# A vision tower's attention setup: head products one by one, or eight heads at once over a masked block diagonal

## The edit

The query matrices of eight heads (128 rows, 16 for each) are made by three products, those of the remaining four heads (64 rows) by three more, and the key matrices likewise: 12 products for 72. VectorE copies the query matrices out with their scale, and spreads the key matrices over a block diagonal: it multiplies them, repeated along the columns, by a 0/1 mask `own_head` that is 1 where a row belongs to a column's head. Two products with the block diagonal replace the 12 of one head each. The mask (128 x 768 f32, 384 KB) is a new input, loaded ahead of attention's weights, and counted in `attn_in`, on which TensorE and VectorE wait.

```diff
-        mq_t = st0_flat[0:HD, 0:HEADS * 64]...
-        mk_t = st0_flat[0:HD, HEADS * 64:2 * HEADS * 64]...
+        mq_t = st0_flat[:, 0:128].rearrange("p (o c) -> p o c", o=2)
+        mk_diag = st0_flat[:, 128:128 + HEADS * 64]
+        own_head = st0_flat[:, 896:896 + HEADS * 64]
...
-        ATTN = 6
+        ATTN = 7
...
-                             (b_attn, d["b_attn"]), (wa_raw[:, 0, :], d["wa_t"][0:128, :]),
+                             (b_attn, d["b_attn"]), (own_head, d["own_head"]), (wa_raw[:, 0, :], d["wa_t"][0:128, :]),
...
-            for h in range(HEADS):
-                qb = (s_ps[1], 64 * h) if h < 8 else (k1_ps, 64 * (h - 8))
-                kb = (k1_ps, 256 + 64 * h) if h < 4 else (y_ps, 64 * (h - 4))
-                head_t(qb[0][0:HD, qb[1]:qb[1] + 64], h * HD)
-                head_t(kb[0][0:HD, kb[1]:kb[1] + 64], EMB + h * HD)
+            for o, rows in ((0, 128), (1, 64)):
+                head_columns(s_ps[1][0:rows, 64 * o:64 * o + 64], 128 * o, rows)
+                head_columns(k1_ps[0:rows, 64 * o:64 * o + 64], EMB + 128 * o, rows)
...
-            for h in range(HEADS):
-                ab = (g_ps, 64 * h) if h < 8 else (s_ps[0], 64 * (h - 8))
-                ins = mm(ab[0][0:64, ab[1]:ab[1] + 64], mq_t[:, h, :], mk_t[:, h, :])
+            mm(g_ps[0:64, :], mq_t[:, 0, :], mk_diag[:, 0:512])
+            ins = mm(s_ps[0][0:64, 0:256], mq_t[0:64, 1, :], mk_diag[0:64, 512:768])
...
-                step(v.tensor_scalar(mq_t[:, 0:8, :], heads_view(s_ps[1], 0, 8), HD ** -0.5, None, ALU.mult))
-                step(v.tensor_scalar(mq_t[:, 8:12, :], heads_view(k1_ps, 0, 4), HD ** -0.5, None, ALU.mult))
-                step(v.tensor_copy(mk_t[:, 0:4, :], heads_view(k1_ps, 256, 4)))
-                step(v.tensor_copy(mk_t[:, 4:12, :], heads_view(y_ps, 0, 8)))
+                for o, rows in ((0, 128), (1, 64)):
+                    c, n = 512 * o, rows // HD
+                    step(v.tensor_scalar(mq_t[0:rows, o, :], s_ps[1][0:rows, 64 * o:64 * o + 64], HD ** -0.5, None, ALU.mult))
+                    step(v.tensor_tensor(mk_diag[0:rows, c:c + 64 * n].rearrange("p (h c) -> p h c", h=n),
+                                         k1_ps[0:rows, 64 * o:64 * o + 64].unsqueeze(1).broadcast_to([rows, n, 64]),
+                                         own_head[0:rows, c:c + 64 * n].rearrange("p (h c) -> p h c", h=n), ALU.mult))
```

More of the change, by code:

```diff
@@ L289, in vit_tower_kernel @@
         st0_flat = st0[:, :, :].rearrange("p a n -> p (a n)")
-        mq_t = st0_flat[0:HD, 0:HEADS * 64].rearrange("p (h c) -> p h c", h=HEADS)
-        mk_t = st0_flat[0:HD, HEADS * 64:2 * HEADS * 64].rearrange("p (h c) -> p h c", h=HEADS)
-        b_attn = st0_flat[0:1, 2 * HEADS * 64:2 * HEADS * 64 + 3 * EMB]
+        mq_t = st0_flat[:, 0:128].rearrange("p (o c) -> p o c", o=2)
+        mk_diag = st0_flat[:, 128:128 + HEADS * 64]
+        own_head = st0_flat[:, 896:896 + HEADS * 64]
+        b_attn = st0_flat[0:1, 1664:1664 + 3 * EMB]
         setup16 = gelu32[0:64, :, :].rearrange("p a n -> p (a n)").bitcast(F16)
@@ L713, in _, with head_columns @@
             pe.wait_ge(setup_v, 8)
[L715 to L718, removed]
-            for h in range(HEADS):
-                qb = (s_ps[1], 64 * h) if h < 8 else (k1_ps, 64 * (h - 8))
-                kb = (k1_ps, 256 + 64 * h) if h < 4 else (y_ps, 64 * (h - 4))
-                head_t(qb[0][0:HD, qb[1]:qb[1] + 64], h * HD)
-                head_t(kb[0][0:HD, kb[1]:kb[1] + 64], EMB + h * HD)
+            def head_columns(o, col, rows):
+                mm(o, wa_raw[:, 0, col:col + rows], cct[:, 0, :], stop=False)
+                mm(o, wa_raw[0:64, 1, col:col + rows], cct[0:64, 1, :], start=False, stop=False)
+                return mm(o, b_attn[0:1, col:col + rows], bias_row[0:1, :], start=False)
+            for o, rows in ((0, 128), (1, 64)):
+                head_columns(s_ps[1][0:rows, 64 * o:64 * o + 64], 128 * o, rows)
+                head_columns(k1_ps[0:rows, 64 * o:64 * o + 64], EMB + 128 * o, rows)
             mm(f_ps[1][0:64, 0:NCH], cct[:, 0, :], cct[:, 0, 0:NCH], stop=False)
@@ L1003, in _ @@
                                mask_k0[0:K1, 0:K1].unsqueeze(1).broadcast_to([K1, 4, K1])))
-            def heads_view(ps, c, n):
-                return ps[0:HD, c:c + 64 * n].rearrange("p (h c) -> p h c", h=n)
             def make_head_matrices():
                 dve.wait_ge(setup_p, 2)
-                step(v.tensor_scalar(mq_t[:, 0:8, :], heads_view(s_ps[1], 0, 8), HD ** -0.5, None, ALU.mult))
-                step(v.tensor_scalar(mq_t[:, 8:12, :], heads_view(k1_ps, 0, 4), HD ** -0.5, None, ALU.mult))
-                step(v.tensor_copy(mk_t[:, 0:4, :], heads_view(k1_ps, 256, 4)))
-                step(v.tensor_copy(mk_t[:, 4:12, :], heads_view(y_ps, 0, 8)))
+                for o, rows in ((0, 128), (1, 64)):
[4 more added lines that the diff above has]
+                                         own_head[0:rows, c:c + 64 * n].rearrange("p (h c) -> p h c", h=n), ALU.mult))
                 split_rows(mv_stack[:, :], f_ps[0][0:64, 0:EMB], setup16[:, 0:EMB])
@@ L1258 @@
     ones_pad[0] = ones_pad[32] = 1
+    own_head = np.zeros((128, HEADS * 64), f)
+    for h in range(HEADS):
+        own_head[h % 8 * HD:h % 8 * HD + HD, h * 64:h * 64 + 64] = 1
     arrays = {
@@ L1261 @@
         "mask_k0": np.concatenate([causal, causal], 1),
-        "neg_lo": -((rows // 32) % 2).astype(f)[:, None], "spread": spread, "bias_row": bias_row, "ones_pad": ones_pad,
+        "neg_lo": -((rows // 32) % 2).astype(f)[:, None], "spread": spread, "own_head": own_head, "bias_row": bias_row, "ones_pad": ones_pad,
         "x": lay(np.asarray(x).reshape(NIMG, NCH, SIDE, PATCH, SIDE, PATCH).transpose(0, 2, 4, 1, 3, 5)).reshape(
```

## The program it belongs to

```python
pooled = x.reshape(Bb, Cc, n, K, n, K).sum(axis=(3, 5))
h = einsum('bcij,ce->bije', pooled, channel_weights)
qkv = layernorm(h) @ W_attn.T + b_attn
att = einsum('bhqd,bhkd->bhqk', q * scale, k)
h = h + where(causal, maximum(att, 0), 0) @ v
h = h + ffn(layernorm(h))
```

## Where the time went without the edit

| what | value |
|---|---|
| median of 3 runs | 1508.53 us (1508.28 to 1508.94) |
| profiled execution, its own time | 1509.63 us |
| its span | 1507.8 us |
| PE busy | 1378.3 us (91%), 17854 instructions |
| DVE / ACT / POOL busy | 1278.2 / 1150.5 / 1089.9 us |
| chain that ended last | PE 51%, DVE 20%, ACT 13%, issue 13% |

### One profiled run, no edit

How to read it: one execution, slowest core, us unless ns; L and a number is a source line. 1 busy time by engine, 2 the same in 40 slices (tenths; PEclk the granted TensorE clock), 3 DMA queues, 4 the chain that set the end, 5 groups by cost and what they waited for, 6 DMA issues and landing times.

```text
span 1507.8 us, 49039 instructions
## 1 busy us (share of the span) xinstructions
PE 1378.3 (91%) x17854; PEld 1050.5 (70%) x17854; DVE 1278.2 (85%) x2751; ACT 1150.5 (76%) x3152; POOL 1089.9 (72%) x1132
## 2 busy tenths in 40 slices
PE   7277999999999999999999999999999999999998
PEld 3145676777777777777777777777777777777687
DVE  3789998999989989989899999999998989987422
ACT  1247888878888888888888888888888888886531
POOL 4466978878878888787887977888878788753410
PEclk9989999999999999999999999999999999999999
DMA  8677776777777777777777777777777767751100
GB/s 314 224 285 253 246 258 218 254 251 245 250 246 256 262 238 242 257 259 259 230 252 249 249 248 241 254 264 234 247 252 257 264 227 253 252 173 35 54 22 16
DMA packets 89892, 342.70 MB, mean 227 GB/s; under 512 B 9897, under 2 KB 37559, under 8 KB 89336
## 3 DMA queue, kind: packets, MB, share of 16 engines
q1 hardware_dynamic: 89656, 339.56, 66.8%
HBM read 318.48 MB, written 19.86 MB: 224 GB/s over the span
## 4 chain that ended last, share of the span: by engine, by line
PE 51%; DVE 20%; ACT 13%; issue 13%; POOL 1%; DMA 1%; DVEq 0%; SPq 0%; ACTq 0%; POOLq 0%
PE f_ps L705 23%; PE y_ps L705 11%; PE s_ps L705 6%; DVE st L1055 5%; DVE g_stack L1049 4%; PE g_ps L705 4%; DVE pooled L1081 3%; PE k_ps L705 3%; ACT unused L587 3%; DVE st L1061 2%; ACT gelu L574 2%; ACT xhat L671 2%; PE m_ps L705 2%; ACT hid L575 2%; ACT p_stack L653 2%
## 5 line engine op out<-in xcount | busy, mean ns | idle before, releaser
L484 POOL TENSOR_TENSOR x_ring<-x_ring 128x768 f32<-128x768 f32 x294 | 535.0, 1825 | 26.6 <-DMA x_ring<-in_x 26.1
L1055 DVE SCALAR_TENSOR_TENSOR st<-s_ps,mask_k 128x392 f32<-128x392 f32 x768 | 425.1, 553 | 37.3 <-PE s_ps L705 36.4
L537 POOL TENSOR_TENSOR hid<-gelu,hid 128x512 f16<-128x512 f32 x294 | 339.5, 1162 | 43.7 <-ACT hid L575 43.6
L705 PE MATMUL f_ps<-w_hi,hid 128*128 128x192 f16 x2352 | 322.7, 246 | 0.7 <-issue 0.7
L705 PE MATMUL f_ps<-w_lo,hid 128*128 128x192 f16 x1176 | 289.2, 246 | 0.0
L1081 DVE TENSOR_REDUCE pooled<-x_ring 128x6 f32<-128x768 f32 x294 | 275.8, 940 | 8.4 <-POOL x_ring L484 8.3
L566 ACT ACTIVATE g_hi<-g_ps 128x392 f16<-128x392 f32 x384 | 190.2, 495 | 116.6 <-PE g_ps L705 115.1
L1049 DVE SCALAR_TENSOR_TENSOR g_stack<-g_hi,neg_lo,g_ps 128x392 f16<-128x392 f16 x384 | 234.7, 611 | 33.4 <-ACT g_hi L566 32.7
L705 PE MATMUL s_ps<-g_stack,p_stack 128*128 128x196 f16 x1536 | 253.9, 251 | 9.8 <-DVE st L1055 8.9
L587 ACT ACTIVATE unused<-x_ring 128x256 f16<-128x256 f32 x588 | 236.4, 410 | 3.7 <-DMA x_ring<-in_x 3.7
L705 PE MATMUL f_ps<-x_hi,w_hi 128*128 128x512 f16 x588 | 224.4, 382 | 5.8 <-ACT hid L575 3.3
(11 more groups left out here) (176 smaller groups left out, 2281.0 us busy)
## 6 DMA issues: line engine op xcount, KB each, us to landing
x_ring<-in_x SPq DMA_DIRECT2D x392, 768.0 KB, 5.8
out<-o_tok SPq DMA_DIRECT2D x49, 384.0 KB, 7.2
x_ring<-in_a_in_t SPq DMA_DIRECT2D x2, 1440.0 KB, 12.2
cx<-xhat SPq DMA_DIRECT2D x124, 4.5 KB
ch<-h_tok SPq DMA_DIRECT2D x124, 4.5 KB
a_out_early<-in_a_out_t SPq DMA_DIRECT2D x1, 1440.0 KB, 18.9
a_out_late<-in_a_out_t SPq DMA_DIRECT2D x1, 1440.0 KB, 20.5
y_t<-in_gate SPq DMA_DIRECT2D x1, 1152.0 KB, 5.7
```

The costliest lines, as they stand in the source:

```text
L484: p.tensor_tensor(w[:, :, 0:PIX // 2], w[:, :, 0:PIX // 2], w[:, :, PIX // 2:PIX], ALU.add).then_inc(x_halved, 1)
L537: p.tensor_tensor(hid[:, b % 2, 1, m, :], gelu32[:, n % GELU_RING, :], hid[:, b % 2, 0, m, :], ALU.subtract).then_inc(hid_set, 1)
L705: return nc.tensor.matmul(o, lhs_t, rhs, start=start, stop=stop)
L1055: v.scalar_tensor_tensor(st0[:, s % S0_RING, :], s_ps[s % 2][:, 0:2 * TOK], 0.0, mask_k0[:, :], ALU.max, ALU.mult).then_inc(relu0_set, 1)
```

## On the chip

The edit hardly moved the run time (-0.44%).

| | before | after |
|---|---|---|
| median | 1508.40 us (6 runs, 1507.40 to 1508.94) | 1501.68 us (6 runs, 1500.59 to 1504.12) |
| ratio of the times | | 0.9956, 95% interval 0.9946 to 0.9966 |
| profiled execution, its own time and its span | 1509.63 us, 1507.8 us | 1501.51 us, 1499.7 us |
| PE busy | 1378.3 us | 1361.3 us |
| mean granted TensorE clock | 0.9908 (12 runs, those beside the experiments) | 0.9883 (6 runs) |

The kernel is faster by 6.7 us; the forecast was 10.5 us.

What follows compares the result with a forecast made beforehand. The prediction took TensorE's head products to set the setup's pace. It summed 11.43 - 0.94 + 0.5 = 11.0 us earlier, took off 0.5 us for the weights' queueing, and predicted 1498.0 us, range 1494.5 to 1503.0 us.

Steps and rivals of the forecast that it cites:

- Four groups for 24 take about 3.9 us: Setup, TensorE: four groups of head products take about 3.9 us, so TensorE is ready near 19.5 us, before VectorE asks.
- The whole wait of 11.43 us goes: Setup, VectorE: its 11.43 us idle before the head matrices vanishes; block 0's last half becomes its limit.
- The copies' block: Setup, VectorE's block of 4.26 us: two small copies and two mask products replace four copies, estimated 0.5 us less.
- the load of the mask: Setup, DMA: 0.39 MB at 419 GB/s makes the loads and block 0's last half 0.94 us later.
- 11.0 was summed: Where VectorE leaves the head matrices (42.20 us before): 11.43 - 0.94 + 0.5 = 11.0 us earlier.
- The two products with the block diagonal cost as much as the 12 that they replace: Products with the block diagonal: the two should cost the same as the 12 replaced; no term in the sum.
- 0.5 us is taken off for the weights' place in the DMA queue: Setup, DMA: the weights' loads queue behind the last patch half for a moment, costing 0.5 us.
- Behind the setup the order of work is unchanged and carries the shift to the end: After the setup: order of work unchanged, and TensorE's 91% carries the whole shift to the end.
- The rival that patch loads, not head products, would set attention's start: Setup: freed VectorE only waits for patch loads, the mask's 0.94 us remain, 1509.5 us; no chance of its own given.

## Looking back

### Why the forecast was right in its direction and 3.8 us too large

The main cause of the gain is that VectorE no longer waits for TensorE's head products in the setup. Before, it idled 11.43 us until the 24 groups of head products were done; with 4 groups it goes from block 0's last patch sum straight to the copies. With the 12 products of those groups made four times over, all else of the change kept, VectorE idled 12.68 us again and the kernel took 1514.2 us instead of 1501.7; with them made twice, TensorE's part ended 0.55 us before that sum was done, and the time stayed at 1502.1.

Point by point:

- *Four groups for 24 take about 3.9 us.* They took 6.1 (12.01 to 18.11 us). The forecast took 0.97 us from a group with 16 columns of weights, but a group with 128 columns took 1.85 us and one with 64 took 1.21. It did not matter: TensorE was ready at 21.3 us, and VectorE reached its copies only at 28.0.
- *The whole wait of 11.43 us goes.* It did: no idle time is left ahead of the copies. The copies' block was shorter by 0.48 us (0.5 forecast: 4.26 to 3.78). But the copies start at 28.04 us, 1.53 us behind the point where that patch sum ended before the change (26.51 us), and only 0.94 us was taken off, for the load of the mask. With the mask set by GpSimd instead of loaded, the sum came about 1.0 us earlier than on the average of four executions with the load, which differ among themselves by up to 1.2 us. VectorE thus left the head matrices 10.38 us earlier where 11.0 was summed.
- *The two products with the block diagonal cost as much as the 12 that they replace.* Nearly: 3.01 us against 2.81. It cost nothing, as VectorE waited for the weights behind them.
- *0.5 us is taken off for the weights' place in the DMA queue.* This term was mis-sized: it measured 2.26 us (10.38 us earlier at the head matrices, 8.12 us at the weights' split). Of that, 1.76 us is a longer time from the last issue to the landing (7.52 us against 5.76), and 0.50 us a longer time for the issues themselves. Before, the DMA engines stood still from 38 to 43 us while VectorE was late, and the weights came right behind one patch half. After the change they stay full up to the weights' arrival, so the weights wait behind bytes that were issued earlier. Issuing them ahead of a patch half brought the split 1.40 us forward and the time to 1497.8 us, more than the split accounts for, with runs 5.6 us apart; leaving out the load of the mask's 0.39 MB brought the split 1.85 us forward and the time to 1500.3, within the spread of the runs. That bytes are the whole of this term is argued and not shown. The Trainium skill, "DMA: Bandwidth & Descriptors", section "Queues, rings and completion order", states that on each DMA engine the descriptors of one ring are consumed in ring order; the run with the weights ahead of the half is in line with it, though it also issued their last part 2.65 us earlier.
- *Behind the setup the order of work is unchanged and carries the shift to the end.* Nearly: 7.86 us at attention's first product became 6.65 us at the first store of output, and stayed between 6.4 and 7.2 us up to 1300 us. After the change the granted clock was lower in that stretch. The window of 60 to 200 us before and then after (stretch, busy us of PE, PEld, DVE, ACT, POOL, PEclk, DMA share, GB/s):

```profile
60.00:200.00 140.00, 106.03 (x1342) 74.75 (x1342) 125.75 (x261) 92.78 (x273) 96.82 (x100) 0.91 0.71 256
```

```profile
60.00:200.00 140.00, 114.38 (x1438) 81.00 (x1439) 124.43 (x266) 99.46 (x296) 98.94 (x105) 0.89 0.74 265
```

  With two levels, 2.4 and 1.2 GHz, 0.91 of 140 us is about 25 us at the lower one and 0.89 about 31 us. (The record counts attention's first 18 to 20 us as 1.00 in both traces, though the products ran at the lower level's pace there, as the last section shows.) Over the runs of all six kernels, each against its own mean, 0.001 of the mean granted clock goes with 0.63 us (39 runs, correlation -0.70). The changed kernel's 0.9883 against 0.9908 is then worth 1.6 us as an estimate. This was argued from the records and not tested by a run. Nor is it shown that the change lowers the clock: the three other kernels with an early TensorE had 0.9892, the one with its work made fourfold 0.9901, but single runs of one kernel range from 0.986 to 0.993.

So 10.5 us forecast became 6.7: 0.6 us by the last patch half, 1.8 us more than allowed for the weights, 0.3 us in their split (11.33 against 11.07 us), and about 1.2 us between attention's start and the first store, for which the clock was argued and not shown. The rival that patch loads, not head products, would set attention's start was half right: after the change patch loads set when VectorE reaches the head matrices, but 9.9 us earlier than the head products did (28.04 against 37.94 us), and behind them the weights' load sets the split.

### What to carry to other kernels

When a wait on one engine goes, look at what stood idle behind it: here the DMA engines had been dry in that time, and once they were full the next load on the path took 1.76 us longer from its issue to its landing. So work out the new path up to the next wait (last patch sum at 28 us, then the bytes queued ahead of the weights), and price a load by that sum rather than by its distance from its issue in the old trace. How much slack a shortened engine has is found cheaply by giving it double work: here 6.1 us more of it cost nothing.

### What the runs showed of the hardware

In this setup an f32 product with more columns of weights cost more, even where the moving operand stayed at 64 columns. In the weight loads of the two traces (start us, us, form), the first before and the second after, a load of 16 columns took 65 ns and one of 128 columns 280 ns. The four loads of 128 columns fill 1.12 of the 1.24 us up to the next product's start, so they were not hidden.

```profile
11.52 0.13 PEld L705 LDWEIGHTS s_ps<-cct,hid 128*16 128x16 f32 x2 [1.98 <-DVE cct L1000]
```

```profile
12.00 1.12 PEld L706 LDWEIGHTS s_ps<-cct,hid 128*128 128x128 f32 x4 [1.98 <-DVE cct L998]
```

The granted clock in the windows is not the pace of the products ahead of its first fall. The trace of the kernel before has 1.00 for a stretch of the setup in which TensorE did nothing, and 0.66 for one in which it was busy 7.7 us of 10 (from two views: stretch, busy us of PE, PEld, DVE, ACT, POOL, PEclk, DMA share, GB/s):

```profile
54.00:60.00 6.00, 0.00 (x0) 0.00 (x0) 5.72 (x6) 0.45 (x3) 4.12 (x2) 1.00 0.65 266
```

```profile
90.00:100.00 10.00, 7.70 (x92) 5.36 (x92) 8.48 (x19) 4.85 (x17) 3.16 (x4) 0.66 0.79 300
```

Read alone, these rows say that the clock was full in the idle setup and fell under load. The products say otherwise. In the trace after the change the same pair of products for `g_ps` took 0.51 us at attention's start and 0.34 us some 18 us later, both under a granted clock given as 1.00:

```profile
60.69 0.51 PE L706 MATMUL g_ps<-p_stack,a_stack 128*128 128x196 f16 x2
...
78.91 0.34 PE L706 MATMUL g_ps<-p_stack,a_stack 128*128 128x196 f16 x2
```

From 84 to 86 us, where the granted clock is 0.50, the pair took 0.51 us again. The group of 48 products for `y_ps` took 2.87 us at 75.63 us (given as 1.00), 2.87 us at 85.72 us (0.50) and 1.57 us at 115.34 us (1.00). So attention's start ran at the pace of the lower level, 1.2 GHz. The trace's records of the clock begin only with a rise, at 78.7 us after the change and at 88.2 us before, in both behind the first group of 48 products; for the time ahead of it nothing is recorded, and the windows show 1.00.

The Trainium skill, "TensorE: Matmul & The Clock Gate", section "What's actually happening", states that the default is the throttled clock and that activity releases it. The pace of these products agrees, 0.51 us ahead of the rise and 0.34 us behind it. After the change the clock fell again at 82 us, when TensorE had been busy 0.60 us in the last 2; what it takes to make it fall is open.
